# Projection chunks two a step, fp32 scores, inputs by batch slices and early first loads in a cross-attention and expert feed-forward kernel

## The diff under test

Keys and queries are kept whole in fp32, in two buffers by group, and a score is one fp32 matmul. The chunks of the next group are spread, two a step (none, 2, 3, 3 in the first group), so the high and low context of two groups is held. Raw context and x come in slices of one batch (200 KB), each split ahead of its use, all low parts on GpSimd after the first group. The first loads go to separate buffers and are issued without waits but one, and the first two chunks start with the high parts alone. The keys and queries lose their low part on VectorE; the order of work in each engine's step is new. The diff, cut to its core:

```diff
-        xraw = craw
-        cT = Halves(ctx, nc, "cT", [P, KC, GT])
-        qT = Halves(ctx, nc, "qT", [P, KC, GT])
-        kT = Halves(ctx, nc, "kT", [P, KC, GT])
+        cT = [Halves(ctx, nc, f"cT{i}", [P, KC, GT]) for i in range(2)]
+        qT = [sb(f"qT{i}", [P, KC, GT]) for i in range(2)]
+        kT = [sb(f"kT{i}", [P, KC, GT]) for i in range(2)]
         v = [sb(f"v{i}", [SQ, D]) for i in range(2)]
         probs = sb("probs", [P, 2, NH * SQ])
-        pT = sb("pT", [SQ, KC, HC * SQ])
+        pT_all = sb("pT", [P, KC, HC * SQ])
+        pT = pT_all[0:SQ, :, :]
...
+        x0raw = kT[1]
+        spare = [flat(probs[:, :, :])[:, i * 2 * D:(i + 1) * 2 * D] for i in range(3)]
+        stages = {("k", 0): spare[0], ("k", 1): spare[1],
+                  ("v", 0): flat(pT_all[:, :, :])[:, 0:2 * D], ("v", 1): spare[2],
+                  ("o", 0): flat(qT[1][:, :, :])[:, 0:2 * D], ("o", 1): spare[0]}
...
+        def chunks_of(n):
+            g, b = divmod(n, GB)
+            if g >= NG - 1:
+                return ()
+            if g == 0:
+                return ((), (0, 1), (2, 3, 4), (5, 6, 7))[b]
+            return (2 * b, 2 * b + 1)
+        order = [("kq", 0, i) for i in range(2 * KC)]
+        for n in range(B + 3):
+            kq_now = [("kq", n // GB + 1, i) for i in chunks_of(n)]
+            turns = [("p", n - 1, c) for c in range(KC)] if has(n - 1) else []
+            order += turns[0:2] + kq_now[0:1] + turns[2:4] + kq_now[1:]
+        place = {use: k for k, use in enumerate(order)}
+        def bank(*use):
+            return Bk[place[use] % 2]
...
+        def ctx_steps(n):
+            if n == 0:
+                return (GB, GB + 1), (GB + 2, GB + 3, 2 * GB)
+            return ((2 * GB + n,) if 2 * GB + n < B else ()), ()
+        def x_steps(n):
+            g, b = divmod(n, GB)
+            return (GB * (g + 1) + 2 * b, GB * (g + 1) + 2 * b + 1) if b < 2 and g < NG - 1 else ()
+        def raw(m, kind):
+            i = m % 2 + (2 if kind == "x" else 0)
+            return craw[:, :, i * SQ:(i + 1) * SQ]
+        def raw_sem(m, kind):
+            return slice_in[m % 2 + (2 if kind == "x" else 0)]
+        def raw_count(m):
+            return 16 * ((m - GB) // 2 + 1)
...
+            def load_w(m, i):
+                src = t.w[m].rearrange("(k p) n -> p k n", p=P)[:, :, i * HD:(i + 1) * HD]
+                sp.dma_start(stages[m, i].rearrange("p (k n) -> p k n", k=KC), src).then_inc(w_in[m, i], 16)
+            def load_x(m):
+                ge(sp, ln1_stats, m - GB + 1)
+                sp.dma_start(xin[0:SQ, m % GB, :], t.x[ds(m * SQ, SQ), :]).then_inc(x_in[m % GB], 16)
+            def load_slice(m, kind):
+                if m < GB + 2:
+                    sp.wait_ge(ctx_lo, GB)
+                else:
+                    sp.wait_ge(xT_lo if kind == "x" else ctx_lo, m - 1)
+                src = (t.xT if kind == "x" else t.ctxT).rearrange("(k p) n -> p k n", p=P)
+                sp.dma_start(raw(m, kind), src[:, :, ds(m * SQ, SQ)]).then_inc(raw_sem(m, kind), 16)
...
+            sp.dma_start(x0raw[:, :, :], t.xT.rearrange("(k p) n -> p k n", p=P)[:, :, 0:GT]).then_inc(x0raw_in, 16)
+            load_w("v", 0)
+            load_w("v", 1)
+            load_w("o", 0)
+            sp.wait_ge(w_lo["k"], 1)
+            load_w("o", 1)
             sp.dma_start(mask[:, :], t.mask).then_inc(consts_in, 16)
             sp.dma_start(bias[:, :], t.bfc.partition_broadcast(SQ)).then_inc(consts_in, 16)
             sp.dma_start(gate_raw[:, :, :], t.gateT.rearrange("(k p) n -> p k n", p=P)).then_inc(gate_in, 16)
...
+            for m in (GB, GB + 1):
+                load_slice(m, "c")
+                load_slice(m, "x")
+            sp.wait_ge(wq_lo, 1)
+            for m in range(GB):
+                load_x(m)
...
+                for m in ctx_steps(n)[0] + ctx_steps(n)[1]:
+                    if m + 2 < B:
+                        load_slice(m + 2, "c")
+                for m in x_steps(n):
+                    if m + 2 < B:
+                        load_slice(m + 2, "x")
...
+                early, late = ctx_steps(n)
                 if has(n - 2):
...
+                    add_bias(n - 2)
+                if has(n - 1):
+                    normalise(n - 1, 1)
+                for m in early:
+                    ctx_low(m)
+                for m in x_steps(n):
+                    x_low(m)
+                for m in late:
+                    ctx_low(m)
+                if has(n - 2):
+                    rstd2(n - 2)
+                if has(n) and n % GB == GB - 1 and n < B - 1:
+                    rstd1(n // GB + 1)
                 if has(n):
+                    normalise(n, 0)
...
+            def kq_copy(g, i):
+                act.wait_ge(B_full, full("kq", g, i))
+                copy((kT if i < KC else qT)[g % 2][:, i % KC, :], bank("kq", g, i)[:, 0:GT]).then_inc(kq_done, 1)
+            def v_copy(m):
+                act.wait_ge(V_full, m + 1)
+                ge(act, PV_full, m - 1)
+                copy(v[m % 2][:, :], Dk[0:SQ, :]).then_inc(v_done, 1)
+            def ctx_high(m):
+                act.wait_ge(raw_sem(m, "c"), raw_count(m))
+                ge(act, V_full, m - 2 * GB + 1)
+                copy(cT[m // GB % 2].hi[:, :, tokens(m)], raw(m, "c")).then_inc(ctx_hi, 1)
+            def x_high(m):
+                act.wait_ge(raw_sem(m, "x"), raw_count(m))
+                act.wait_ge(B_full, full("kq", m // GB - 1, 2 * KC - 1))
+                copy(xT.hi[:, :, tokens(m)], raw(m, "x")).then_inc(xT_hi, 1)
...
+            def step(n):
+                g, b = divmod(n, GB)
+                early, late = ctx_steps(n)
+                now = chunks_of(n)
+                routed = b == 3 and has(n - 7)
+                for m in early:
+                    ctx_high(m)
+                for m in x_steps(n):
+                    x_high(m)
...
+                if has(n):
+                    exponentials(n, 1)
+                if has(n - 3):
+                    x2T_high(n - 3)
+                for m in late:
+                    ctx_high(m)
+                if has(n):
+                    exponentials(n, 2)
+                for i in now[1:2]:
+                    kq_copy(g + 1, i)
...
+            def step(n):
                 if has(n):
...
+                    masks(n, 0)
                 if has(n - 1):
...
+                    invert(n - 1, 1)
+                    ge(dve, PV_full, n - 1)
+                    for c in (0, 1):
+                        p_copy(n - 1, c)
+                if has(n):
+                    masks(n, 1)
+                    peaks(n, 0)
+                    peaks(n, 1)
+                if has(n - 2):
+                    residual(n - 2)
+                    ln2(n - 2)
                 if has(n - 1):
...
+                    p_copy(n - 1, 2)
+                    p_copy(n - 1, 3)
+                if has(n + GB):
+                    ln1(n + GB)
+                if has(n - 3):
+                    x2T_low(n - 3)
                 if has(n):
...
+                    invert(n, 0)
                 if has(n - 1):
...
+                    dve.wait_ge(y_hi, n)
+                    low_part(nc.vector, yT.lo[:, :, :], attended_rows(), yT.hi[:, :, :]).then_inc(y_lo, 1)
+            for n in range(B + 3):
+                step(n)
...
+            def bank_free(*use):
+                k = place[use] - 2
+                if k >= 0:
+                    kind, m, i = order[k]
+                    if kind == "kq":
+                        pe.wait_ge(kq_done, kq_count(m, i))
+                    else:
+                        pe.wait_ge(p_done, p_count(m, i))
...
+            def kq(g, i):
+                if g and i in (0, 1, 2, 3) and (i == 0 or g == 1):
+                    pe.wait_ge(ctx_lo, GB * (g + 1))
+                if i == KC:
+                    pe.wait_ge(xT_lo, GB * (g + 1))
+                bank_free("kq", g, i)
+                weights, moving = operands(g, i)
+                out = bank("kq", g, i)[:, 0:GT]
                 for k in range(KC):
...
+                    last = product(nc, out, weights, moving, (whole, k, slice((i % KC) * P, (i % KC + 1) * P)),
+                                   (whole, k, whole), k == 0, k == KC - 1)
+                last.then_inc(B_full, 1)
...
+            pe.wait_ge(w_hi["k"], 1)
+            pe.wait_ge(ctx_hi, GB)
+            for i in (0, 1):
+                for k in range(KC):
+                    nc.tensor.matmul(bank("kq", 0, i)[:, 0:GT], w["k"].hi[:, k, i * P:(i + 1) * P], cT[0].hi[:, k, :],
+                                     start=k == 0, stop=False)
+            pe.wait_ge(w_lo["k"], 1)
+            for i in (0, 1):
+                for k in range(KC):
+                    nc.tensor.matmul(bank("kq", 0, i)[:, 0:GT], w["k"].lo[:, k, i * P:(i + 1) * P], cT[0].hi[:, k, :],
+                                     start=False, stop=False)
+            pe.wait_ge(ctx_lo, GB)
+            for i in (0, 1):
```

(241 more changed lines are left out.)

536 lines of the change are left out of this document (159 added, 377 removed).

## The computation

```python
B, SQ, D, NH, DK = 32, 100, 512, 16, 32
q = layernorm(x) @ WQ.T ; k = ctx[:, :100] @ WK.T ; v = ctx[:, :100] @ WV.T   # per head of 32
scores = einsum('bhqd,bhkd->bhqk', q, k) / sqrt(DK) ; scores = where(causal, scores, -inf)
y = softmax(scores) @ v
x = x + y @ Wfc.T + bfc
xn = layernorm(x)
# feed-forward: each expert takes the top 12 tokens of each batch by softmax(xn @ gate_w.T)
x = x + scatter(expert(xn[top 12])) + Wd(gelu(Wg xn) * Wu xn)
```

## Where the time went without the edit

| quantity | value |
|---|---|
| time, median of 3 | 1873.48 us (1868.55 to 1875.37) |
| profiled execution, its own time | 1873.7 us |
| its span | 1872.2 us |
| TensorE busy | 1764.0 us, 94% |
| VectorE busy | 912.9 us, 49% |
| ScalarE busy | 785.0 us, 42% |
| GpSimd busy | 441.9 us, 24% |
| DMA | 216.84 MB, mean 116 GB/s |

### Its profile

How to read it: one execution, slowest core, us unless ns; L and a number is a source line. 1 busy time by engine, 2 the same in 40 slices (tenths; PEclk the granted TensorE clock), 3 DMA queues, 4 the chain that set the end, 5 groups by cost and what they waited for, 6 DMA issues and landing times.

```text
span 1872.2 us, 30405 instructions
## 1 busy us (share of the span) xinstructions
PE 1764.0 (94%) x11428; PEld 1556.8 (83%) x11428; DVE 912.9 (49%) x1477; ACT 785.0 (42%) x2043; POOL 441.9 (24%) x486
## 2 busy tenths in 40 slices
PE   5799899899896999999999999999999999999996
PEld 4577677677674889999999999999999999999995
DVE  4665765866764433222224545445454545444441
ACT  3555655655654311111113444444444444444431
POOL 2433533543433004000001111212221112212110
PEclk9899999999998999999999999999999999999998
DMA  5123323322323524222124555555554555555521
GB/s 182 36 62 116 106 65 113 111 81 93 120 84 126 177 74 71 68 68 66 57 79 153 168 152 153 156 159 151 155 151 148 147 157 155 150 154 154 156 40 17
DMA packets 97374, 216.84 MB, mean 116 GB/s; under 512 B 10420, under 2 KB 34072, under 8 KB 97276
## 3 DMA queue, kind: packets, MB, share of 16 engines
q1 hardware_dynamic: 81500, 177.11, 29.6%
q0 software_dynamic: 15776, 38.40, 9.1%
HBM read 170.06 MB, written 45.40 MB: 115 GB/s over the span
## 4 chain that ended last, share of the span: by engine, by line
PE 66%; DVE 1%; ACT 1%; POOL 0%; issue 0%; ACTq 0%
PE psG L80 7%; PE psG L82 7%; PE psG L81 7%; PE psU L80 7%; PE psU L82 7%; PE psU L81 7%; PE psY L80 7%; PE psY L81 7%; PE psY L82 7%; PE psY L1157 1%; DVE h_lo L87 0%; POOL out L1094 0%; DVE hg L1321 0%; ACT h_hi L1195 0%; ACT hg L1219 0%
## 5 line engine op out<-in xcount | busy, mean ns | idle before, releaser
L1219 ACT ACTIVATE hg<-psG 128x384 f32<-128x384 f32 (+1 forms) x192 | 95.3, 496 | 615.9 <-PE psU L82 615.9
L1321 DVE TENSOR_TENSOR hg<-psU,hg 128x384 f32<-128x384 f32 (+1 forms) x192 | 108.1, 563 | 470.4 <-ACT hg L1219 470.4
L80 PE MATMUL psY<-dn_hi,h_hi 128*128 128x512 f32 x584 | 229.5, 393 | 2.1 <-DVE h_lo L87 2.1
L82 PE MATMUL psY<-dn_hi,h_lo 128*128 128x512 f32 x584 | 230.7, 395 | 0.0
L81 PE MATMUL psY<-dn_lo,h_hi 128*128 128x512 f32 x584 | 230.2, 394 | 0.0
L459 ACT ACTIVATE probs<-probs,peak 100x100 f32<-100x100 f32 x512 | 186.1, 367 | 64.2 <-DVE peak L623 64.2
L87 DVE TENSOR_TENSOR gu_lo<-gu_raw,gu_hi 128x1024 fp32r<-128x1024 f32 x135 | 165.5, 1226 | 45.2 <-ACT gu_hi L1195 45.2
L1080 POOL DMA_INDIRECT xg<-after_attention_normed,idx_gather x48 | 48.4, 1009 | 549.9 <-PE psY L1157 535.5
L87 DVE TENSOR_TENSOR h_lo<-hg,h_hi 128x384 fp32r<-128x384 f32 (+1 forms) x192 | 108.3, 564 | 122.0 <-ACT h_hi L1195 122.0
L367 POOL TENSOR_TENSOR probs<-probs,total 100x800 f32<-100x800 f32 x64 | 97.6, 1525 | 292.7 <-DVE total L628 292.7
L1195 ACT ACTIVATE h_hi<-hg 128x384 fp32r<-128x384 f32 (+1 forms) x192 | 101.6, 529 | 128.3 <-DVE hg L1321 128.3
(11 more groups left out here) (163 smaller groups left out, 4114.0 us busy)
## 6 DMA issues: line engine op xcount, KB each, us to landing
gu_raw<-in_wgu SPq DMA_DIRECT2D x135, 512.0 KB, 4.3
dn_raw<-in_wdn SPq DMA_DIRECT2D x136, 256.0 KB, 3.2
craw<-in_ctxT SPq DMA_DIRECT2D x8, 800.0 KB, 6.5
craw<-in_xT SPq DMA_DIRECT2D x8, 800.0 KB, 7.2
xin<-in_x SPq DMA_DIRECT2D x32, 200.0 KB
xres<-in_x SPq DMA_DIRECT2D x32, 200.0 KB
after_attention<-x SPq DMA_DIRECT2D x32, 200.0 KB
after_attention_normed<-xn SPq DMA_DIRECT2D x32, 200.0 KB
```

The lines of the kernel that those rows point to most:

```text
L80: nc.tensor.matmul(out, lhs.hi[li], rhs.hi[ri], start=first, stop=False)
L82: return nc.tensor.matmul(out, lhs.lo[li], rhs.hi[ri], start=False, stop=last)
L1219: nc.scalar.activation(hg[:, f % 2, 0:n], G[f % 2][:, 0:n], ACT.Gelu).then_inc(gelu_done, 1)
L1321: nc.vector.tensor_tensor(hg[:, f % 2, 0:n], U[f % 2][:, 0:n], hg[:, f % 2, 0:n], ALU.mult)\
```

## On the chip

Change in run time: -3.1%.

The changed kernel takes 1813.72 us (median of 4 runs, 1812.96 to 1814.99), the kernel before 1871.95 us beside it: ratio 0.969, 95% interval 0.9669 to 0.971, so 58 us or 3.1% faster. The forecast was 1799 us, 1768 to 1828.

What follows compares the result with a forecast made beforehand. TensorE was taken as the limit most of the time in attention, with holes left by other engines. Scores 35, holes 30 and start 8 us sum to 73 us saved, giving 1799 us, range 1768 to 1828.

Steps and rivals of the forecast that it cites:

- holes that other engines leave: Attention, 120 to 260 us: TensorE busy 128 of 140 us, the limit most of the time; holes 6 us a group.
- 30 of 42 us of holes: Attention, seven groups: two chunks in each step would return about 30 us of 42 us of TensorE holes.
- the 20 us that were to show little work on TensorE: Attention, 120 to 140 us, a step without chunks: little TensorE work against VectorE busy 17.3 of 20 us.
- 13 to 14 us: Attention steps with two chunks each: TensorE would have 13 to 14 us of work a step, VectorE about 10.
- The fp32 scores: Attention scores: 79 to 130 ns each instead of 196, so 33 to 60 us removed, say 40, of which 35 count.
- the eight chunks of a group 36 us: Key and query projections: a group's eight chunks, in one step of four, take about 36 us of TensorE.
- The start: First loads of the kernel: issuing them together, high parts first, should return about 8 us.
- The row that the forecast named: Kernel start: key chunks said to wait 11.3 us for the low part of the key weights.
- strongest way to slower: Attention scores: fp32 records in four row strips run serially at 260 ns, 266 us instead of 100, about 1960 us in all.
- The sum of 73 us: Whole kernel: 35 us from scores, 30 from holes and 8 from the start, so about 1800 us.

## Afterwards

### Why the forecast was right in sign and range, and which term was mis-sized

The main cause of the gain is the spread of the projection chunks over the four steps of a group. With everything else of the change kept (and one order swap on VectorE that was worth 9 us), putting the eight chunks back into one step cost 40.0 us: 1844.73 instead of 1804.69 us. The trace says how: six groups (batch 4 to batch 28) took 399.4 instead of 362.0 us on the same 3,265 matmul records, 23.0 us of it idle time of TensorE and 14.4 us the same matmuls at a mean granted clock of 0.96 instead of 1.00.

Point by point:

- That TensorE is the limit with holes that other engines leave, and that chunks put into the short steps would fill them, was right. The forecast put 30 of 42 us of holes in seven groups on it. In six of them TensorE's idle time fell from 37.4 to 8.2 us, 29.2 us; in the first group it rose by 1.9 us, which makes 27.3. But the spread is worth more than its holes, 40 us, because of the clock that comes with them. Two of the readings behind the step were loose: the 20 us that were to show little work on TensorE beside a busy VectorE have TensorE busy 17.1 us too, and a step holds 14.9 us of TensorE's work now, where 13 to 14 us were forecast.
- The fp32 scores were forecast at 35 us and gave about 8: alone in the old kernel 7.6 us (interval 5 to 10 us), and going back to three matmuls a score in the changed kernel, on rounded parts alone, cost 8.3 us. This is the term that was mis-sized. I took the busy time of the rows, 100 us for 1,536 records, as what the scores hold the engine for. But records overlap: each lasts 260 ns while the next four start 90 ns after it, and a row's busy time counts those tails, which also lie over the work of other rows. The starts tell what a block holds: 1.39 us a batch for 48 records before, 0.89 us for 32 after; three matmuls again gave 1.20 us. The fall of the row from 100 to 31 us is mostly such tails: by the starts it is 0.50 us a batch, 16 us in all. And of these the old kernel saved only half, because the shorter block counts only where TensorE doesn't wait: with the fp32 scores alone the step with the chunks and the one behind it lost 0.5 and 0.4 us, and the last short step kept its 11.3 us. In the changed kernel, where TensorE hardly waits, the saving may lie between 8 and 16 us; no run put the high and low parts back there. The same slip made the eight chunks of a group 36 us in the forecast: a chunk holds TensorE about 2.4 us (201.26 to 203.65 us in the timeline of the changed kernel), eight of them 19 us; that step did no harm to the sum, since the idle time was read from the engine's total. The Trainium skill says in "Perfetto Trace Analysis", section "Identifying the Most-Contended Engine", that TensorE's matmul busy share is not a good measure of how close a kernel is to the roofline, because pipelined instructions look smaller in the trace. Here it misleads on the price of one group too, and the other way round: the rows looked larger, 100 us for blocks that held the engine about 44 us (32 x 1.39, an estimate), and they sum to 69 us less for about 8 us of time.
- The start was forecast at 8 us: the scores of batch 0 begin 11.3 us earlier (38.5 instead of 49.8 us), of which 9.6 us are idle time of TensorE (20.7 to 11.1 us). The row that the forecast named, an 11.3 us wait for the low part of the key weights, was the wait for the first matmul and shrank only to 8.8 us; the larger part, 7.1 us, came from later waits: 4.3 us for the low part of x and 5.1 us for low parts of keys and queries went, and 2.3 us for the low part of the query weights came. No run undid this part alone, so it is read from the traces only.
- Not forecast, a gain: the clock. In the six groups it rose from 0.98 to 1.00. Over 414 us 2% are about 8 us, an estimate from these two means. The fp32 scores alone took 8.1 us of busy time out of the same batches with the clock at 0.98 as before. Together that is 16 of the 18.9 us of busy time that the six groups lost.
- Not forecast, a loss: the last group, 40.9 instead of 33.2 us. The new order on VectorE puts residual and norm statistics ahead of the last copies of probabilities, so that the second attend waits 2.4 us a step. Where chunks stand between, that is hidden; the last group has none. Moving the two copies ahead took the last group to 33.3 us and the kernel to 1804.69 us, 9.0 us less.
- Not forecast, a smaller loss: a slice for group 2 was split at the end of step 0, where ScalarE waited 3.6 us for its load with half of the exponentials of the first batch behind it. Split a step later, the kernel took 1811.42 us, 2.3 us less.
- The forecast's strongest way to slower was that fp32 matmuls in four strips run one after the other, 260 ns each. They do not: 32 records take 0.89 us a batch, 28 ns each. Its price of about 1960 us was also added up wrongly: 166 us more for the scores and 38 us less for holes and start give about 2000 us.

The sum of 73 us was 15 above the measured 58: the scores gave 27 us less and the last group cost 7.7 us, while the clock (about 8), the start (3.3 more than forecast), the first group (3.2) and the steps behind the last scores (3.7) gave back about half of that. That the time fell inside the range is so in part luck: one term was four times too large, and gains that were not forecast closed about half of the gap. With the swap the whole comes to 68 us: 40 from the spread, 7.6 from the scores, 11.3 at the start (read from the traces), and about 9 us that no run tells apart (VectorE's lighter step, low parts moved to GpSimd, loads by slices). These 9 us lie nearly all in the six groups: 408.1 us with fp32 scores alone in the old kernel, 399.4 us with the chunks bunched again in the new one.

### What to carry to other kernels

Where an in-order engine is the limit and its work is uneven by step, spreading a block of independent work is worth the idle time it fills, and besides it the clock that the idle time cost. Size a change in small matmuls by the starts in the timeline, from the first of a block to the first of the next, never by the busy time of a row, and count it only in the steps where the engine does not wait for others anyway. And look at the steps that the spread does not reach, the first and the last: an order that the filler hides elsewhere shows there at full price.

### What the runs showed of the hardware that I had not expected

- Waits of 2.4 us of TensorE, one in each 13.6 us step of the last group, went with a granted clock that fell from 2.4 to 1.2 GHz for a part of each step (mean 0.87); with waits of 0.8 us in steps of 11.1 us it stayed at 2.4 GHz (1.00). In that group the clock gave as much back as the idle time itself: 4.0 us beside 3.6 us. The Trainium skill, "TensorE: Matmul & The Clock Gate", section "What's actually happening", has the throttled state as the default, which activity releases; the two traces agree.
- In four row strips a fp32 score is two records and a fp32r matmul is one, and a record of either holds TensorE about as long: 28 ns against 25 to 29 ns (0.89 us for 32 records, 1.20 and 1.39 us for 48). So here the number of records set the price, two against three.
- Loading inputs by slices of 400 B rows took DMA packets under 512 B from 10,420 to 39,764, and the group periods are shorter in spite of it. ScalarE's longest wait for a slice in attention was the 3.6 us of step 0. No run changed the slices alone, so their own cost is open.
